# Softmax sums by ScalarE's accumulator, inverted by VectorE and turned by TensorE, in place of products with a pattern

### What does this kernel compute?

```python
Q = (query @ w_q.T).reshape(B, Sq, H, D_K).transpose(0, 2, 1, 3)
...
scores = jnp.einsum('bhqd,bhkd->bhqk', Q, K) / jnp.sqrt(jnp.float32(D_K))
scores = jnp.where(masked_val == 0, NEG_INF, scores)      # first layer only
probs = jax.nn.softmax(scores, axis=-1)
ctx = jnp.einsum('bhqk,bhkd->bhqd', probs, V)
ctx = ctx.transpose(0, 2, 1, 3).reshape(B, Sq, H * D_K)
return ctx @ w_o.T
```

### Which lines change?

ScalarE's exponentials also give the sum of their row (`accum_out`) into `DEN`, with the heads in the order of the output's columns. VectorE inverts the 16 sums of a tile, each repeated 16 times, into `RDT` of 128x256 (`invert`). TensorE transposes it in two pieces into the place where the products with the pattern stood, and ScalarE copies that to `RCT` in place of its logarithm and exponential. The pattern and its products go. `invert` of a tile stands in slot 2 of the unit after the tile's last exponentials.

```diff
-                    for what in range(2):
-                        for side in range(2):
-                            for half in range(2):
-                                r = 2 * half + u % 2
-                                for c in range(2):
-                                    q = r ^ c
-                                    left = VA[0:SK, b, 4 * c + r, side, :] if what == 0 else \
-                                        cst("pair")[0:SK, 32 * side:32 * side + 32]
-                                    x = e.matmul(PS[32 * q:32 * q + 32, 6, 256 * what + P * c:256 * what + P * c + P], left,
-                                                 PT[0:SK, 2 * (u % 2) + half, 2 * c + side, :],
-                                                 start=(side == 0), stop=(side == 1))
+                    for side in range(2):
+                        for half in range(2):
+                            r = 2 * half + u % 2
+                            for c in range(2):
+                                q = r ^ c
+                                x = e.matmul(PS[32 * q:32 * q + 32, 6, P * c:P * c + P], VA[0:SK, b, 4 * c + r, side, :],
+                                             PT[0:SK, 2 * (u % 2) + half, 2 * c + side, :], start=(side == 0), stop=(side == 1))
+                    if u % 2:
+                        w.wait_ge("d_rc", 16 * l + n + 1)
+                        for c in range(2):
+                            x = e.transpose(PS[:, 6, 256 + P * c:256 + P * c + P], RDT[:, n % 2, P * c:P * c + P], ident)
                     x.then_inc(S["s_o"], 1)
...
+                    n = u // 2
+                    if l or n > 3:
+                        w.wait_ge("d_rc", 16 * l + n - 3)
                     for i in range(4):
                         h = 4 * half + i
-                        x = e.activation(SM[:, z, h, :], src[:, i, :], ACT.Exp, bias=MX[:, z, h:h + 1])
+                        g = 8 * (i // 2) + 2 * ((2 * half + u % 2) ^ (i // 2)) + i % 2
+                        x = e.activation(SM[:, z, h, :], src[:, i, :], ACT.Exp, bias=MX[:, z, h:h + 1],
+                                         accum_out=DEN[:, n % 4, g:g + 1])
...
-                    e.activation(RCT[:, s, :], PS[:, 6, 256:512], ACT.Ln).then_inc(*own.up())
-                    w.wait_ge("a_own", own.n)
-                    e.activation(RCT[:, s, :], RCT[:, s, :], ACT.Exp, scale=-1.0).then_inc(S["a_rc"], 1)
+                    e.copy(RCT[:, s, :], PS[:, 6, 256:512]).then_inc(S["a_rc"], 1)
...
+                def invert(n):
+                    w.wait_ge("a_ex", 64 * l + 4 * n + 4)
+                    if l:
+                        w.wait_ge("s_ta", E0)
+                    if l or n > 1:
+                        w.wait_ge("s_o", 32 * l + 2 * n - 2)
+                    e.reciprocal(RDT[:, n % 2, :].rearrange("p (h d) -> p h d", h=16),
+                                 DEN[:, n % 4, :].unsqueeze(2).broadcast_to([P, 16, 16])).then_inc(S["d_rc"], 1)
...
+                    if slot == 2 and here and u and u % 2 == 0:
+                        invert(u // 2 - 1)
```

More of the change, by code:

```diff
@@ L69, in constants @@
         ("side", np.concatenate([(p // 32 % 2 == i) & (p % 32 // 16 == j) for i in range(2) for j in range(2)], 1)),
-        ("pair", np.broadcast_to((j[:, :64] < 16) | (j[:, :64] >= 48), (P, 64))),
     ]
@@ L145 @@
     + ["a_ss", "a_sl", "a_at", "a_yt"]
-    + ["dv", "d_ln", "d_h", "d_v", "d_cap", "d_mx", "d_pt", "d_cx", "d_x", "d_ln2", "d_hr", "d_lg", "d_sn", "d_sel", "d_ps"]
+    + ["dv", "d_ln", "d_h", "d_v", "d_cap", "d_mx", "d_pt", "d_rc", "d_cx", "d_x", "d_ln2", "d_hr", "d_lg", "d_sn", "d_sel", "d_ps"]
     + ["d_sum", "d_ri", "d_as", "d_add", "d_xt", "d_wc", "d_di", "d_ac", "d_kt", "d_bq", "d_xc", "d_tot", "d_pad", "d_cnt"]
@@ L179, in build @@
         BX = sb("BX", [P, 4, ROW])
+        RDT = BX.rearrange("p s n -> p (s n)")[:, 0:512].rearrange("p (s n) -> p s n", s=2)
         XT = sb("XT", [P, 3, 2, P])
@@ L216, in build @@
         Z = sb("Z", [P, ROW])
+        DEN = sb("DEN", [P, 4, 16])
         TU = sb("TU", [P, NTL], I32)
@@ L1482, in main @@
                     if u == NU:
-                        if slot == 2 and l:
+                        if slot == 0:
+                            invert(NT - 1)
+                        elif slot == 2 and l:
                             turned(v)
@@ L1495, in main @@
                         highest(u, 1)
-                    elif slot == 4:
+                    if slot == 2 and here and u and u % 2 == 0:
+                        invert(u // 2 - 1)
+                    if slot == 4:
                         if 0 <= v < NU and l:
```

### What does the profiler show before the change?

The page is one execution under the profiler, slowest core; times in us unless marked ns, Lnnn a source line. Parts: engine busy times, 40 slices in busy tenths (PEclk is TensorE's granted clock), DMA queues, the critical chain, the costliest instruction groups (busy, mean ns, idle before and its releaser), DMA issues. The chain is left out here.

```text
span 987.2 us, 23137 instructions
## 1 busy us (share of the span) xinstructions
PE 855.9 (87%) x6360; PEld 640.9 (65%) x6360; DVE 643.7 (65%) x3201; ACT 479.0 (49%) x1602; POOL 614.7 (62%) x530
## 2 busy tenths in 40 slices
PE   5888888868899999879999998779889999999960
PEld 3566666654588889547777776547667777677640
DVE  3678877753355555356899999776556666565547
ACT  3777778562033333247666674303444444454430
POOL 1006666777167777694055667776778888888860
PEclk9899999887999999999999998898999999999975
DMA  9998621109699997661022243998999988888888
GB/s 319 344 378 295 232 78 64 35 13 343 184 275 317 316 275 109 136 201 45 6 86 88 94 154 124 421 330 198 206 239 207 155 148 150 154 154 161 144 279 291
DMA packets 133649, 191.19 MB, mean 194 GB/s; under 512 B 17925, under 2 KB 111054, under 8 KB 132499
## 3 DMA queue, kind: packets, MB, share of 16 engines
q1 hardware_dynamic: 85170, 126.74, 39.5%
q0 software_dynamic: 41280, 54.57, 28.3%
q10 hardware_dynamic: 7072, 8.40, 2.7%
HBM read 101.14 MB, written 99.77 MB: 204 GB/s over the span
## 5 line engine op out<-in xcount | busy, mean ns | idle before, releaser
L986 POOL DMA_INDIRECT buf<-R,RI x240 | 236.2, 984 | 216.4 <-ACT R L1155 104.5
L1034 POOL DMA_INDIRECT yb<-YT,DI x98 | 151.5, 1546 | 61.6 <-DVE DI L1615 35.8
L777 PE MATMUL PS<-R,XT 128*128 x632 | 152.2, 364 | 0.0
L1623 DVE COPY XT<-PS 128x256 f32<-128x256 f32 x222 | 93.7, 422 | 45.8 <-PE PS L325 42.0
L320 PE MATMUL PS<-R 128*128 128x256 f32 (+2 forms) x352 | 110.3, 443 | 12.9 <-DMA R<-in_ctxT 10.4
L777 PEld LDWEIGHTS PS<-R,XT 128*128 128x128 f32 x632 | 104.7, 194 | 7.5 <-issue 0.7
L1034 POOL DMA_INDIRECT yb<-AS_,DI x62 | 95.9, 1547 | 19.8 <-issue 11.0
L793 PE MATMUL PS<-R,AT 128*128 (+1 forms) x316 | 101.3, 403 | 0.1
L1912 DVE TENSOR_TENSOR AC<-SL,PS 128x128 f32<-128x128 f32 (+1 forms) x158 | 43.1, 273 | 87.1 <-ACT SL L1330 86.3
L1155 ACT ACTIVATE R<-R,MX 128x120 f32<-128x120 f32 x256 | 80.1, 387 | 32.6 <-DVE MX L1445 32.5
L320 PEld LDWEIGHTS PS<-R 128*128 128x128 f32 (+1 forms) x352 | 64.1, 200 | 42.0 <-issue 33.2
(11 more groups left out here) (210 smaller groups left out, 1859.2 us busy)
## 6 DMA issues: line engine op xcount, KB each, us to landing
R<-in_ew SPq DMA_DIRECT2D x64, 384.0 KB, 5.4
BX<-buf SPq DMA_DIRECT2D x128, 140.0 KB
yb<-Z SPq DMA_DIRECT2D x34, 512.0 KB, 7.5
R<-buf SPq DMA_DIRECT2D x94, 140.0 KB
R<-in_w SPq DMA_DIRECT2D x8, 1536.0 KB, 16.4
buf<-Z SPq DMA_DIRECT2D x8, 1120.0 KB, 13.7
R<-yb SPq DMA_DIRECT2D x16, 512.0 KB, 3.9
R<-yb SPq DMA_DIRECT2D x8, 1024.0 KB, 15.2
```

The source lines that it names most:

```text
L777: x = e.matmul(PS[:, 2 + j % 2, 0:2 * wd], XT[:, j % 3, k, :], src[:, bass.ds(regs[j], 1), k * 2 * wd:(k + 1) * 2 * wd].rearrange("p a n - ...
L986: e.indirect_dma_start(out=(buf1 if l else buf0)[:, :], out_offset=bass.IndirectOffsetOnAxis(ap=RI[:, n % 6, k:k + 1].bitcast(U32), axis=0 ...
L1034: e.indirect_dma_start(out=yb[:, :], out_offset=bass.IndirectOffsetOnAxis(ap=DI[:, j:j + 1].bitcast(U32), axis=0), in_=(YTS0 if i < E0 els ...
L1623: e.tensor_copy(XT[:, j % 3, :, :], two(PS[:, j % 2, 0:256])).then_inc(S["d_xt"], 1)
```

### How long did it take before?

| | |
|---|---|
| time, median of 3 | 987.52 us |
| profiled execution, own time | 989.27 us |
| its span, first to last instruction | 987.2 us |
| mean granted TensorE clock | 0.950 |
| busy TensorE, VectorE, ScalarE, GpSimd | 855.9, 643.7, 479.0, 614.7 us |
| first attention, about | 30 to 220 us |
| second attention, about | 440 to 640 us |

### What was expected?

TensorE and VectorE were taken to share the limit, VectorE alone late in the second attention. 987.5 us plus 30 (20 for the second attention, 10 for the first) gave about 1018 us, range 998 to 1042.

### Faster or slower?

Slower: a run takes 2.8% more time than it did.

The changed kernel takes 1012.42 us (median of 8 runs, 1011.61 to 1016.33) against 985.26 us for the kernel before (median of 8 runs, the three from above among them): 1.028 times the time, 95% interval 1.026 to 1.030, about 27 us more. Its profile has a span of 1010.0 us and a mean granted TensorE clock of 0.933, against 987.2 us and 0.950.

A forecast was written before the change was run, and what follows sets the result against it.

The forecast's parts named there:

- The price of the wide reciprocal: VectorE, each row tile: inverting 256 columns at 6.3 ns per further column takes about 1.8 us, 28 us per attention.
- The second attention: 440 to 640 us: VectorE's 173 of 200 us busy become 201; with unused room at the head, 20 us longer.
- The first attention: 30 to 220 us: VectorE's 140 of 190 us become 169, ScalarE's 142 become 160 to 185; 10 us longer.
- The missing price of the reads: ScalarE, 256 reads per attention: 23 to 48 us more; little cost in the second, almost nothing left free in the first.
- The saving: TensorE, each attention: 18 us of products go, new transposes give back 8 us, so it gains 10 us.
- rival forecast of 982 us: Both attentions: 0.4 us reciprocal adds 6 us each, reads fit idle time, TensorE's saving decides; faster by over 0.3%, chance 0.05.
- The price of the new transposes: TensorE, each attention: four transposes take 1.04 us, so two more for each of 16 row tiles give back 8 us.
- VectorE's new wait for the exponentials: First attention: VectorE waits on ScalarE's exponentials, counted within the 10 us there, with no size of its own.

### Why the kernel became slower, and where the prediction held and missed

The main cause is VectorE's reciprocal of 256 columns, once in each tile of 128 rows: 1741 ns each, 55.7 us in all. Added alone to the kernel before, it makes 1012.43 us out of 983.7, as much as the whole change. Made narrow in the changed kernel (a reciprocal of 16 columns, 242 ns, and a copy that repeats them, 314 ns), it leaves 992.64 us. Beside it the change has a second cost, ScalarE's reads of its accumulator, 16 us when added alone, and a saving of 13 to 15 us from the products and the exponential that go. These two nearly cancel.

The prediction was 1018 us in a range of 998 to 1042, which is 30 us above the 987.5 us that it started from. Measured were 1012.42 us, 27 us above the kernel before. The total came out, but not by every term:

- The price of the wide reciprocal. From a reciprocal of 32 columns and one of 1 column it was worked out as 6.3 ns per column, 1.8 us each. Measured: 1741 ns, which is 6.2 ns for each further column. Held. The Trainium skill, "VectorE: DVE Perf Modes", section "First, the fixed hardware budget", says that the reciprocal runs as an iterative divide with a repeat count of 8. Taken as 8 cycles a column at the 0.96 GHz that the same page gives under "Specifications", that would be 8.3 ns a column, as an estimate from the page; the trace has 6.2 ns, so it does not bear this estimate out.
- The second attention, where VectorE was busy 57.44 of 60 us in its full stretch, was to become 20 us longer. It became 18.2 us longer, and VectorE was busy 57.99 of 60 us. Held. The wide reciprocal alone lengthened it by 19.3 us.
- The first attention was to become 10 us longer and became 12.1. The sum came out near, but not by its terms. It set 10 us for a fuller VectorE, a fuller ScalarE and the wait between them together, and gave the reads no price of their own. Alone they lengthen the first attention by 14.9 us and the second by 0.1 us; the wide reciprocal alone lengthens the first by 11.2 us. The missing price of the reads is the step that failed: ScalarE was busy 46.82 of 60 us there, yet its work lies in a chain, from the maxima over the exponentials to the copies that TensorE waits for, and each read adds 0.09 us to it although the engine has idle time elsewhere. With the reads alone, TensorE's waits for ScalarE's copies in the first attention grew by 9.8 us of the 14.9. How the other 5 us build up was not isolated.
- The saving. The prediction counted 10 us per attention for TensorE and left it out of the sum; only its rival forecast of 982 us uses it. With both costs added and the old work kept, the kernel takes 1025.71 us, with attentions 8.6 and 2.5 us longer than in the changed kernel. So the saving, ScalarE's exponential included, shows in the first attention and is mostly lost in the second, where VectorE limits. That this omission hid the missing price of the reads is luck. The three terms measured for the first attention (14.9 and 11.2 less 8.6, 17.5 us) do not simply add up to its 12.1 us either, since the costs overlap in part: reads and wide reciprocal together lengthen it by 20.7 us, not 26.1.
- The price of the new transposes. The prediction took 1.04 us for four; that row is of eight, so two more in each of 16 tiles would be 4 us by it, not 8. In the changed kernel the two took 6.57 us in 30 to 220 us and 6.97 us in 440 to 640 us, so the 8 us came out near by luck.
- VectorE's new wait for the exponentials was named as a part of the loss. It cost 1.5 us of idle time in all.
- The rival forecast of 982 us rested on a wide reciprocal of 0.4 us, 6 us more per attention. The kernel with the narrow inversion comes near that (0.56 us for both instructions, 17.8 us in all) and took 992.64 us, 0.9% more than before (interval 0.6 to 1.2%), not less. The reads against the saving make 1 to 3 us of these 9. The narrow inversion itself should make the rest: at the rate of the wide one (28.7 us of time for 55.7 us of VectorE) its 17.8 us come to about 9 us, an estimate that no run isolates.

Left open: outside the two attentions the profile of the kernel before is longer than that of the changed one, 625.2 against 617.7 us. Its execution took 989.27 us against a median of 985.26, so some 4 us belong to that one execution; the rest was not traced. Differences of a few us between two attention lengths are to be read with this in mind.

### What carries over to other kernels?

Invert first and repeat afterwards: here a reciprocal on VectorE was paid by the output column, so 16 values repeated 16 times cost 1.74 us in one instruction and 0.56 us in two.

Price a change by stage. The same reads cost 15 us in the first attention, where ScalarE makes all the copies of the turned probabilities that TensorE waits for, and nothing in the second, where VectorE makes half of them and is itself the fullest engine from 500 to 560 us; the runs do not separate these two differences.

An engine with a fifth of its time free is not free for work that lies ahead of what others wait for.

### What did the runs show of the hardware that was not expected?

TensorE lost 960 instructions, but its busy time fell only from 855.9 to 853.2 us. Two pairs of kernels with the same number of TensorE instructions show what stands behind this. The wide reciprocal, added alone to the kernel before, raised TensorE's busy time from 855.9 to 872.1 us, at a mean granted clock of 0.937 instead of 0.950. Made narrow in the changed kernel, it lowered it from 853.2 to 842.1 us, at 0.946 instead of 0.933. So the changed kernel runs TensorE more often at the lower clock. After the wait of 1.30 us shown above, the granted clock in the changed kernel (from:to, length, busy times, then the clock) was:

```profile
512.00:517.00 5.00, 4.58 (x42) 3.60 (x42) 4.86 (x22) 4.22 (x24) 2.91 (x3) 1.00 0.26 91
517.00:520.00 3.00, 1.90 (x24) 1.63 (x25) 2.85 (x13) 0.31 (x4) 1.62 (x2) 0.97 0.25 96
520.00:523.00 3.00, 3.00 (x13) 2.28 (x12) 2.90 (x17) 2.76 (x13) 1.79 (x3) 0.50 0.26 96
523.00:530.00 7.00, 7.00 (x56) 5.36 (x56) 6.79 (x29) 5.83 (x31) 3.39 (x4) 0.98 0.18 64
```

A granted 0.50 is the lower of the two levels, 1.2 GHz, and the same eight transposing products took almost twice as long in it, in the timeline of TensorE:

```profile
514.19 1.04 PE L479 MATMUL PS<-C,R 128*120 128x128 f32 x8
...
521.00 1.92 PE L479 MATMUL PS<-C,R 128*120 128x128 f32 x8
```

From 510 to 540 us the clock of the changed kernel was 0.89 (the first line), that of the kernel before 1.00 (the second):

```profile
510.00:540.00 30.00, 26.41 (x212) 20.05 (x211) 28.89 (x140) 20.46 (x103) 15.33 (x16) 0.89 0.21 78
...
510.00:540.00 30.00, 27.26 (x302) 20.95 (x300) 28.74 (x151) 19.82 (x72) 17.21 (x18) 1.00 0.23 86
```

So the wide reciprocal also costs TensorE 11 to 16 us of busy time. How much of the kernel's 27 us is paid this way no run isolates.
